# TensorE's order between the attention items and the main expert tiles

## The edit

The early tiles get banks of their own for their row transposes (bank 5), hidden transposes (bank 4) and results (bank 6); the rank and table outputs both use bank 7; U and V take the two pairs of banks in the other order; the main tiles' row and hidden transposes swap banks. ScalarE instead of VectorE copies and scales the early results. TensorE's early work gets new places among the steps of the routing chain, some cut into pieces (`ks`), and the last early tile ends between the halves of the first main tile. U has a semaphore of its own (`u_full_a`), so the sigmoid needs no V. Gather and addition on GpSimd are as before but for the semaphore's name.

```diff
-        ps_place, ps_table = bank[6], bank[7]
-        ps_U_a, ps_V_a, ps_Y_a, ps_XH_a = bank[0:2], bank[2:4], bank[4], bank[5]
-        XH_A = (("x", 0), ("x", 1), ("h", 0), ("x", 2), ("h", 1), ("h", 2), ("x", 3), ("x", 4), ("h", 3), ("h", 4))
+        ps_place, ps_table = bank[7], bank[7]
+        ps_U_a, ps_V_a, ps_Y_a, ps_X_a, ps_H_a = bank[0:2], bank[2:4], bank[6], bank[5], bank[4]
         ps_place_a, ps_table_a = ps_XQNL[:, QT * E:(QT + EARLY_TT + 1) * E], ps_XQNL[:, P:P + FIELDS * EARLY]
         ps_U, ps_V = bank[0:2], bank[2:4]
-        ps_X, ps_H, ps_Y = bank[4], bank[5], bank[6:8]
+        ps_X, ps_H, ps_Y = bank[5], bank[4], bank[6:8]
...
-            def from_xh(kind, a):
-                act.wait_ge(xh_full_a, XH_A.index((kind, a)) + 1)
-                if kind == "x":
-                    act.activation(rowsT_a[a % 2], ps_XH_a[:, 0:D], ACT.Copy).then_inc(xh_out_a, 1)
-                else:
-                    act.activation(hidT_a, ps_XH_a[:, :], ACT.Copy).then_inc(xh_out_a, 1)
+            def rows_early(a):
+                act.wait_ge(x_full_a, a + 1)
+                act.activation(rowsT_a[a % 2], ps_X_a[:, 0:D], ACT.Copy).then_inc(x_out_a, 1)
+
+            def products_early(a):
+                act.wait_ge(h_full_a, a + 1)
+                act.activation(hidT_a, ps_H_a[:, :], ACT.Copy).then_inc(h_out_a, 1)
 
             def sigmoid_early(a):
-                act.wait_ge(uv_full_a, a + 1)
-                act.activation(sig_a[a % 2], ps_U_a[a % 2][:, :], ACT.Sigmoid).then_inc(sig_made_a, 1)
+                act.wait_ge(u_full_a, a + 1)
+                act.activation(sig_a[a % 2], ps_U_a[(a + 1) % 2][:, :], ACT.Sigmoid).then_inc(sig_made_a, 1)
+
+            def result_early(a):
+                if a == 0:
+                    act.wait_ge(table_a_read, 3)
+                if a >= 2:
+                    act.wait_ge(scattered, 16 * (a - 1))
+                act.wait_ge(y_full_a, a + 1)
+                act.activation(y_a[a % 2], ps_Y_a[:, 0:D], ACT.Copy, scale=weight_of_a[:, a:a + 1]).then_inc(y_made_a, 1)
 
...
-                            from_xh("x", 0)
+                            rows_early(0)
                         if n == 5:
                             act.preload_act_table(ACT.Sigmoid)
-                            from_xh("x", 1)
+                            rows_early(1)
                             sigmoid_early(0)
-                            sigmoid_early(1)
-                            from_xh("h", 0)
...
-            from_xh("x", 2)
-            from_xh("h", 1)
+            sigmoid_early(1)
+            rows_early(2)
+            products_early(0)
             sigmoid_early(2)
 
             act.wait_ge(diff_made, 1)
             for k in range(TOP):
                 act.activation(part[:, k, :], diff[:, :], ACT.Sigmoid, scale=(-1.0, 1.0)[k]).then_inc(parts_made, 1)
-            from_xh("h", 2)
-            from_xh("x", 3)
+            result_early(0)
+            products_early(1)
+            result_early(1)
+            rows_early(3)
             sigmoid_early(3)
-            from_xh("x", 4)
+            products_early(2)
+            result_early(2)
+            rows_early(4)
             sigmoid_early(4)
-            from_xh("h", 3)
-            from_xh("h", 4)
+            products_early(3)
+            result_early(3)
 
...
             copy_rows(0, 0)
+            products_early(4)
             copy_rows(1, 1)
             sigmoid(0, 0)
+            result_early(4)
...
             def hidden_early(a):
+                bank_a = (a + 1) % 2
                 dve.wait_ge(sig_made_a, a + 1)
-                dve.tensor_tensor(hid_a[a % 2], ps_U_a[a % 2][:, :], sig_a[a % 2], ALU.mult).then_inc(u_used_a, 1)
+                dve.tensor_tensor(hid_a[a % 2], ps_U_a[bank_a][:, :], sig_a[a % 2], ALU.mult).then_inc(u_used_a, 1)
                 dve.wait_ge(u_used_a, a + 1)
-                dve.tensor_tensor(hid_a[a % 2], ps_V_a[a % 2][:, :], hid_a[a % 2], ALU.mult).then_inc(hid_made_a, 1)
-
-            def result_early(a):
-                if a >= 2:
-                    dve.wait_ge(scattered, 16 * (a - 1))
-                dve.wait_ge(y_full_a, a + 1)
-                dve.tensor_scalar(y_a[a % 2], ps_Y_a[:, 0:D], weight_of_a[:, a:a + 1], None, ALU.mult).then_inc(y_made_a, 1)
+                dve.wait_ge(uv_full_a, a + 1)
+                dve.tensor_tensor(hid_a[a % 2], ps_V_a[bank_a][:, :], hid_a[a % 2], ALU.mult).then_inc(hid_made_a, 1)
 
...
                     if early == "tiles":
-                        if n == STATISTICS2 + 1:
+                        if n == STATISTICS2 + 3:
                             hidden_early(0)
-                        if n == STATISTICS2 + 2:
-                            hidden_early(1)
-                            result_early(0)
...
-            hidden_early(2)
-            result_early(1)
+            hidden_early(1)
...
+            hidden_early(2)
             for k in range(TOP):
-                if k == 1:
-                    result_early(2)
...
             hidden_early(3)
-            hidden_early(4)
+            dve.wait_ge(hid_made_a, EARLY - 1)
+            dve.sem_inc(hid_made, 1)
...
-            result_early(3)
-            result_early(4)
-
-
-            dve.sem_inc(hid_made, FREE_UV)
-            dve.sem_inc(y_made, FREE_Y)
+            hidden_early(4)
+            dve.wait_ge(hid_made_a, EARLY)
+            dve.sem_inc(hid_made, 1)
 
...
             hidden(0, 0)
+            dve.wait_ge(y_made_a, EARLY)
+            dve.sem_inc(y_made, FREE_Y)
             with dve.Fori(0, LOOPED // 2) as i:
...
-            def to_xh(kind, a):
...
+            def rows_in_early(a):
+                if a > 0:
+                    pe.wait_ge(x_out_a, a)
+                pe.wait_ge(gathered_a[a % 2], 16 * (a // 2 + 1))
+                for k in range(KC):
+                    ins = pe.transpose(ps_X_a[:, k * P:(k + 1) * P], rows_a[a % 2][:, k * P:(k + 1) * P], ident[:, :])
+                ins.then_inc(x_full_a, 1)
+
+            def hidden_in_early(a):
+                if a > 0:
+                    pe.wait_ge(h_out_a, a)
+                pe.wait_ge(hid_made_a, a + 1)
+                for k in range(HC):
+                    ins = pe.transpose(ps_H_a[:, k * P:(k + 1) * P], hid_a[a % 2][:, k * P:(k + 1) * P], ident[:, :])
+                ins.then_inc(h_full_a, 1)
 
             def early_expert(a):
                 return pe.value_load(expert_a[0:1, a:a + 1], min_val=0, max_val=E - 1)
 
-            def up_early(a, half):
+            def up_early(a, half, ks=range(KC)):
                 w, dst = ((w1_sb, ps_U_a), (w2_sb, ps_V_a))[half]
                 if half == 0:
-                    pe.wait_ge(xh_out_a, XH_A.index(("x", a)) + 1)
+                    pe.wait_ge(x_out_a, a + 1)
                     if a >= 2:
                         pe.wait_ge(hid_made_a, a - 1)
                 e = early_expert(a)
-                for k in range(KC):
-                    ins = pe.matmul(dst[a % 2][:, :], rowsT_a[a % 2][:, k * P:(k + 1) * P],
+                for k in ks:
+                    ins = pe.matmul(dst[(a + 1) % 2][:, :], rowsT_a[a % 2][:, k * P:(k + 1) * P],
                                     w[:, bass.ds(e * (KC * H) + k * H, H)], start=k == 0, stop=k == KC - 1)
-                if half == 1:
-                    ins.then_inc(uv_full_a, 1)
-
-            def down_early(a):
-                pe.wait_ge(xh_out_a, XH_A.index(("h", a)) + 1)
-                if a >= 1:
-                    pe.wait_ge(y_made_a, a)
+                if KC - 1 in ks:
+                    ins.then_inc((u_full_a, uv_full_a)[half], 1)
+
+            def down_early(a, ks=range(HC)):
+                if 0 in ks:
+                    pe.wait_ge(h_out_a, a + 1)
+                    if a > 0:
+                        pe.wait_ge(y_made_a, a)
                 e = early_expert(a)
-                for k in range(HC):
+                for k in ks:
                     ins = pe.matmul(ps_Y_a[:, 0:D], hidT_a[:, k * P:(k + 1) * P],
                                     w3_sb[:, bass.ds(e * (HC * D) + k * D, D)], start=k == 0, stop=k == HC - 1)
-                ins.then_inc(y_full_a, 1)
+                if HC - 1 in ks:
+                    ins.then_inc(y_full_a, 1)
 
             def one_round(b, par, prev=True, now=True, nxt=True, early=None):
                 for n in range(STEPS):
                     if now and n % 2 == 0:
                         score_pair(b, par, n)
+                    if early == "tiles" and n == ROWS:
+                        rows_in_early(1)
...
+                    if early == "tiles" and n == NORMS2:
+                        up_early(0, 0)
+                        up_early(0, 1)
+                        up_early(1, 0)
                     if prev:
                         if n == NORMS2:
                             norms2_in(b - 1, nxt, early)
                         if n == LOGITS:
+                            if early == "tiles":
```

(68 more changed lines are left out.)

## The computation

```python
# attention: queries from layernorm(x), keys and values from the context
wq = (q @ Wq).reshape(b, sq, HEADS, DEPTH).transpose(0, 2, 1, 3)
wk = (k @ Wk).reshape(b, sk, HEADS, DEPTH).transpose(0, 2, 1, 3)
wv = (v @ Wv).reshape(b, sk, HEADS, DEPTH).transpose(0, 2, 1, 3)
scores = jnp.einsum('bhqd,bhkd->bhqk', wq, wk) / jnp.sqrt(jnp.asarray(DEPTH, jnp.float32))
scores = scores - (1.0 - vm) * NEG - causal[None, None, :, :]
probs = jax.nn.softmax(scores, axis=-1)
out = jnp.einsum('bhqk,bhkd->bhqd', probs, wv)
...
# mixture of experts
logits = jnp.einsum('bsd,de->bse', x, Wg)
top_vals, top_idx = jax.lax.top_k(logits, TOP_K)
probs = jax.nn.softmax(top_vals, axis=-1)
for e in range(E):
    u = jnp.einsum('bsd,dh->bsh', x, W1[e])
    v = jnp.einsum('bsd,dh->bsh', x, W2[e])
    h = u * jax.nn.sigmoid(u) * v
    y = jnp.einsum('bsh,hd->bsd', h, W3[e])
    out = out + y * weights[..., e][..., None]
...
x = x + jnp.tanh(g_xattn[0]) * attention(layernorm(x), ctx, ctx, mask, Wq, Wk, Wv)
x = x + jnp.tanh(g_ffn[0]) * experts(layernorm(x), Wg, W1, W2, W3)
```

## The kernel as it stood

| | |
|---|---|
| time, median of 3 runs | 498.77 us (494.46 to 499.49) |
| profiled execution: its time, its span | 496.99 us, 495.0 us |
| TensorE (PE) busy | 458.2 us, 93% of the span |
| VectorE (DVE) busy | 283.6 us, 57% |
| ScalarE (ACT) busy | 236.4 us, 48% |
| mean granted TensorE clock | 0.983 |

### Its profile

The page is one execution under the profiler, slowest core; times in us unless marked ns, Lnnn a source line. Parts: engine busy times, 40 slices in busy tenths (PEclk is TensorE's granted clock), DMA queues, the critical chain, the costliest instruction groups (busy, mean ns, idle before and its releaser), DMA issues.

```text
span 495.0 us, 9382 instructions
## 1 busy us (share of the span) xinstructions
PE 458.2 (93%) x2692; PEld 309.9 (63%) x2693; DVE 283.6 (57%) x978; ACT 236.4 (48%) x524; POOL 156.7 (32%) x160
## 2 busy tenths in 40 slices
PE   6999999999999897899889699999999999999991
PEld 5766777776777675575547456666566656666651
DVE  5489989898989799977586022333322222233330
ACT  2489888888787776875210122222222322222220
POOL 5211112121212112613312524444444444444322
PEclk9999999999999999989989899999999999999997
DMA  5956474756573734212200213322222222323211
GB/s 174 317 180 211 163 217 179 201 191 201 184 206 119 210 135 158 100 44 64 44 11 12 53 25 52 48 47 42 42 42 42 42 44 45 50 46 48 36 21 21
DMA packets 36590, 50.33 MB, mean 102 GB/s; under 512 B 3920, under 2 KB 22992, under 8 KB 36560
## 3 DMA queue, kind: packets, MB, share of 16 engines
q1 hardware_dynamic: 29024, 39.60, 24.9%
q0 software_dynamic: 7536, 10.36, 13.4%
HBM read 23.73 MB, written 9.44 MB: 67 GB/s over the span
## 4 chain that ended last, share of the span: by engine, by line
PE 53%; issue 2%; ACT 1%; DVE 1%; DMA 1%; POOLq 0%; DVEq 0%; ACTq 0%
PE bank L1466 24%; PE bank L1482 11%; PE bank L1328 4%; PE bank L1475 3%; PE bank L1339 2%; PE bank L1228 2%; PE bank L1456 2%; PE bank L1432 1%; PE bank L1242 1%; DMA out_rows<-y,scatter_row 1%; PE bank L1215 1%; PE bank L1314 1%; PE bank L1299 1%; ACT area L627 0%; PE bank L1260 0%
## 5 line engine op out<-in xcount | busy, mean ns | idle before, releaser
L1466 PE MATMUL bank<-w_sb,rowsT 128*128 x272 | 128.4, 595 | 1.0 <-ACT rowsT L707 0.7
L609 ACT ACTIVATE probs<-probs,neg_max 128x256 f32<-128x256 f32 x256 | 113.8, 502 | 15.3 <-DVE neg_max L790 14.7
L790 DVE CUSTOM_DVE_ANT_0 probs<-bank,penalty 128x256 f32<-128x256 f32 x256 | 95.7, 418 | 12.3 <-PE bank L1215 6.0
L1113 DVE TENSOR_TENSOR hid<-bank,sig 128x512 f32<-128x512 f32 x34 | 23.5, 692 | 138.2 <-ACT sig L699 138.2
L553 POOL DMA_INDIRECT out_rows<-y,scatter_row x34 | 53.6, 1575 | 110.7 <-DVE y L1120 107.7
L1228 PE MATMUL bank<-ident,probs 128*128 128x128 f32 x512 | 79.8, 281 | 1.2 <-DVE probsT L798 1.2
L1466 PEld LDWEIGHTS bank<-w_sb,rowsT 128*128 128x128 f32 x272 | 48.4, 190 | 38.0 <-issue 36.6
L1228 PEld LDWEIGHTS bank<-ident,probs 128*128 128x128 f32 x512 | 60.0, 144 | 18.8 <-issue 10.1
L1482 PEld LDWEIGHTS bank<-w_sb,hidT 128*128 128x128 f32 x272 | 51.6, 190 | 22.2 <-issue 16.9
L1482 PE MATMUL bank<-w_sb,hidT 128*128 x272 | 64.4, 379 | 0.9 <-ACT hidT L703 0.9
L707 ACT ACTIVATE rowsT<-bank 128x256 f32<-128x256 f32 x34 | 13.0, 383 | 104.8 <-PE bank L1456 104.8
(11 more groups left out here) (196 smaller groups left out, 545.4 us busy)
## 6 DMA issues: line engine op xcount, KB each, us to landing
w_sb<-in_L_ffn_W SPq DMA_DIRECT2D x24, 512.0 KB, 6.3
k_stack<-k_parts SPq DMA_DIRECT2D x32, 256.0 KB, 2.5
q_stack<-q_parts SPq DMA_DIRECT2D x32, 256.0 KB, 2.5
c_in<-in_ctx SPq DMA_DIRECT2D x8, 256.0 KB, 5.9
x_in<-in_x SPq DMA_DIRECT2D x8, 256.0 KB, 2.9
out_rows<-x_res SPq DMA_DIRECT2D x8, 256.0 KB, 2.2
xn_rows<-xn_b SPq DMA_DIRECT2D x8, 256.0 KB, 2.1
mask_in<-in_mask_BxS_ik SPq DMA_DIRECT2D x8, 128.0 KB, 4.3
```

The source lines that it names most:

```text
L609: ins = act.activation(probs[:, n % NSM, t, :], probs[:, n % NSM, t, :], ACT.Exp, bias=neg_max[:, n % NSM, t:t + 1], scale=-1.0)
L790: ins = dve.tensor_tensor_reduce(out=probs[:, n % NSM, t, :], in0=score_bank(b_par, n)[:, t * S:(t + 1) * S], in1=penalty[b_par][:, t, :], ...
L1466: ins = pe.matmul(dst[par][:, :], rowsT[:, par, k * P:(k + 1) * P], w[:, bass.ds(e * (KC * H) + k * H, H)], start=k == 0, stop=k == KC - 1)
```

## On the chip

The kernel now needs 1.4% less time.

The changed kernel takes 488.37 us (median of 4 runs, 487.86 to 489.81) where the kernel before took 496.62 us in the runs beside it; the ratio is 0.9861, with a 95% interval of 0.9824 to 0.9899. So it is faster by 1.4% (1.0% to 1.8%). Its profiled execution took 489.81 us, with a span of 487.8 us.

The account below looks back on a forecast made before the run. Between attention and main tiles TensorE and VectorE's routing chain wait for each other in turn; afterwards TensorE bounds. From 498.8 us, gains of 6.7 (idle time) and 1.3 (clock), together 8.0, gave 490.8 us, range 486 to 496.

Parts of the forecast that it names:

- the term for idle time: Between the last attention item and the main tiles: of 9.7 us TensorE idle time, 3 stay, a gain of 6.7 us.
- When the chain's steps come: Routing chain ahead of the main tiles: logits 4 us sooner, rank matmul 6 us, tables 8 to 9 us.
- The reason given for the logits: Logits come 4 us sooner since three early projections no longer stand ahead of the attention output's transposes.
- The clock: Same stretch: one drop of 1.7 us may go, narrow table matmuls may still bring the other; counted as 1.3 us.
- Banks and ScalarE's copies: Early tiles: separate banks drop the one order through a shared bank, and ScalarE copies the results; no separate size given.
- The way to slower: Denser order lowers the granted clock over the whole stretch, giving about 503 us; slower by over 1% had chance 0.05.
- The price put on it: Slow projections cost 1.7 us more per tile in five tiles, 8.5 us, plus an estimated 4 for the second layer.

## Looking back

### Why the prediction was right, and where its steps were off

The prediction was 490.8 us in a range of 486 to 496; measured were 488.37. It forecast a gain of 8.0 us and the medians are 8.25 apart; 2.15 of the 2.4 us between forecast and measurement are its starting value, 498.77 us where the kernel before took 496.62 beside the changed one. That the gain came out so close is partly luck: the term for idle time was about 1 us too large, and the term for everything else as much too small.

**The main cause.** TensorE's new order is what makes the kernel faster: between attention and the main tiles the same 252 matmuls now leave it idle for 4.97 us instead of 10.5 to 10.8. With the full granted clock (1.00) in both traces, that stretch took 62.39 us before and 56.04 after, 6.35 us less (6.50 against a second trace of the changed kernel). With TensorE's new order, but VectorE scaling the early results again and the early transposes waiting as with one shared bank, the kernel took 486.16 us where the whole change took 487.05 and the kernel before 496.05 on the same chip. (That run kept the sigmoid's start on U alone and the exchanged bank pairs of U and V; neither was tested by itself.) Two kinds of step carry the gain, and taking each back gave time back. First, work is put between a transpose and the matmul that needs ScalarE's copy of it: with the last early tile's hidden transposes and down projection again directly behind each other, a wait of 1.47 us was back and the stretch was 1.4 to 1.55 us longer; with that tile's projections ahead of the tables' matmuls, waits of 1.45 and 1.47 us were back and it was 2.95 us longer. Second, the routing chain gets its matmuls as soon as their operands are there: with the rank matmuls put behind four pieces of early work the kernel took 491.47 us, 4.4 us more; VectorE stood idle 5.11 us for the ranks, and TensorE later waited 2.53 us for VectorE.

The Trainium skill, in "PSUM — Partial Sum Buffer", section "Engine vs sequencer instructions", says that matmuls start and complete in program order. The trace agrees: in the last mentioned run four hidden transposes stood waiting 2.53 us for VectorE, and the next tile's projection behind them in the program did not pass them.

**Idle time: the step held, a little too large.** The prediction kept 3 us of 9.7 idle, a gain of 6.7. Between the end of attention (the last transposes of its probabilities) and the first main tile's second-layer matmuls the gain was 10.80 - 4.97 = 5.83 us (5.6 against the second trace of the kernel before). At the full clock in both, the other 0.8 of the 6.35 us is busy time (51.85 against 51.07 us), for which the prediction had no term and which no run explains. Left over are waits for ScalarE's copies of rows (0.77 and 1.35 us), 0.43 and 0.67 us at the first main tile, and in one trace 1.40 us for the first early gather.

**When the chain's steps come: right direction, too much.** It put the logits 4 us, the rank matmuls 6 and the tables 8 to 9 us sooner. Counted from the end of attention, at full clock in both, the router matmuls came 3.0 us sooner (12.38 against 15.39; 11.99 in the second trace of the changed kernel), the rank matmuls 4.8 (18.39 against 23.21) and the tables 6.0 (31.26 against 37.22). The reason given for the logits was misread: three early projections were to leave the place ahead of the attention output's transposes, but in the trace of the kernel before only one stands there (the first row), and the three behind it (x12) stay ahead of the norm's transposes after the change too:

```profile
228.47 1.98 PE L1328 MATMUL bank<-w_sb,area 128*128 x4 [0.18 <-issue]
230.29 1.04 PE L1260 MATMUL bank<-ident,outT 128*128 128x128 f32 x8
...
231.38 5.32 PE L1328 MATMUL bank<-w_sb,area 128*128 x12
236.53 0.60 PE L1314 MATMUL bank<-ident,area 128*128 128x128 f32 x4
236.97 0.60 PE L1152 MATMUL bank<-ident,xn_b 128*128 128x128 f32 x4
238.89 1.99 PE L1339 MATMUL bank<-w_sb,area 128*128 x8 [1.32 <-issue]
240.71 0.95 PE L1277 MATMUL bank<-wg_sb,xT 128*128 128x8 f32 x8
```

Besides that one projection (1.98 us), what left the way to the router matmuls (the last row) is the first early tile's hidden transposes and its second-layer matmuls with their wait (0.60 + 1.32 + 1.99 us); two matmuls of a projection (1.12 us) came in. Left out for the tables was VectorE's gating of tile 2, 1.4 us, which now stands between the slots and the hot tensors.

**The clock: under-sized for one trace, and not a fixed term.** The prediction let 1.3 us come back from a lowered clock. Against the first trace of the kernel before it was 3.4 of the 4.18 us of busy time that went; but a second trace of the same kernel had the full clock in the stretch, 51.85 us busy instead of 55.25, although its waits were the same within 0.2 us. The clock does fall behind long waits sometimes: with the rank matmuls late, it did behind 2.53 us, for 1.6 us of extra busy time, at a granted clock of 0.50 (1.2 GHz) to begin with. Of the 8.25 to 9.0 us between the medians, 6.35 us are the order's. The other 1.9 to 2.65 us are in the size of such clock losses, and in the runs on one chip the kernel before had mean clocks of 0.980 to 0.984, the changed one 0.981 to 0.990. The fastest executions of the kernel before and of the changed one, 491.90 and 486.20 us, are 5.7 us apart, about what the order alone gives. Whether fewer waits are the reason for the rest was not isolated and stays open.

The Trainium skill, in "TensorE: Matmul & The Clock Gate", section "What's actually happening", says of a kernel's start that the number of matmuls at the low clock changes from run to run, because the gate's timing is not tied to the kernel's. The traces show such a change in the middle of a kernel: the same eight projections took 5.39 us in one execution and 3.69 in the other. Whether for the page's reason, no run here shows.

**Banks and ScalarE's copies: given a share that they do not have.** The prediction named both as parts of the gain. With both taken back, the banks by their waits, the kernel took 486.16 us against 487.05, and the stretch was 0.64 us shorter. The shared bank's wait, 0.5 us, only shortened the next one, and scaling on VectorE fitted into the chain's slack.

**The way to slower did not come.** A denser order was to lower the clock over the whole stretch. In both traces of the changed kernel the granted clock there was 1.00. The price put on it was also too low: the eight projections at 5.39 us, from which it was worked out, had a granted clock of 0.68 over their length and of 0.50 (1.2 GHz) only in their middle, so 1.7 us is the price of one drop and not of projections that run at the lower level throughout.

### What to carry to other kernels

Where engines run in program order, look for pairs of a transpose and the matmul that needs its copy: each cost 1.2 to 1.5 us here when nothing stood between, and half a projection (U or V alone) of 1.9 us hid it. Feed a serial chain on another engine the moment its operand is ready, and keep the independent work for the time of its answer. Take a second trace of the kernel before counting a lowered clock as a gain: here it was 3.4 us in one execution and nothing in the next.

### What the runs showed of the hardware

- The lowered clock moves between executions of one kernel. In the first trace of the kernel before it fell into the stretch between attention and the main tiles (granted 0.95); in the second it did not (1.00), but attention had a granted clock of 0.96 instead of 0.99 and ended 6.4 us later (231.68 against 225.28).
- A wait of 1.4 us after the narrow table matmuls was followed by eight second-layer matmuls at 3.56 us in the first trace of the kernel before, and at 1.99 us in its second trace and with the last early tile's projections ahead of the tables, with the tables' 7.26 us the same each time. So that wait alone does not decide it.
- Moving a copy to an engine that is less busy can cost. In the changed kernel ScalarE's program has the scaling of early tile 3 ahead of the increment that lets the first main transposes write, and TensorE waited 0.43 us for that increment (the row "ACTq L720"); with the scaling on VectorE that wait was gone.
